# Smaller groups in the opening norm, a block-wise norm at the end of an FFN stage, and bias rows placed amid the sums

**Profiler page.** How to read it: one execution, slowest core, us unless ns; L and a number is a source line. 1 busy time by engine, 2 the same in 40 slices (tenths; PEclk the granted TensorE clock), 3 DMA queues, 4 the chain that set the end, 5 groups by cost and what they waited for, 6 DMA issues and landing times. The chain is left out here.

```text
span 3376.6 us, 76185 instructions
## 1 busy us (share of the span) xinstructions
PE 3209.5 (95%) x32272; PEld 1567.8 (46%) x32272; DVE 2158.8 (64%) x3596; ACT 1519.3 (45%) x3484; POOL 126.4 (4%) x458
## 2 busy tenths in 40 slices
PE   8999999996889999999999999999999869999999
PEld 4444444443444444545444454554445434444443
DVE  2454425426789888888878888898898535441541
ACT  2221102104566766676676577567667532110110
POOL 0000000000000000000000000000000000000000
PEclk9999999997999999999999999999999769999999
DMA  3022322113111111021111111111211022232121
GB/s 121 0 87 62 87 81 57 56 57 103 39 31 43 36 62 43 27 83 40 44 48 49 61 33 58 40 41 39 71 42 40 5 93 71 64 87 81 57 55 69
DMA packets 97936, 191.09 MB, mean 57 GB/s; under 512 B 10312, under 2 KB 35656, under 8 KB 95296
## 3 DMA queue, kind: packets, MB, share of 16 engines
q1 hardware_dynamic: 97600, 186.22, 18.0%
HBM read 171.25 MB, written 14.94 MB: 55 GB/s over the span
## 5 line engine op out<-in xcount | busy, mean ns | idle before, releaser
L1748 PE MATMUL psum<-dl_xt,dl_wqkv 128*128 128x512 f32 x1536 | 762.6, 620 | 9.7 <-DVE dl_qkv L1380 9.7
L1380 DVE SCALAR_TENSOR_TENSOR dl_qkv<-psum,dl_par,dl_qkv 128x511 f32<-128x511 f32 (+2 forms) x576 | 428.7, 744 | 36.8 <-ACT dl_tails L1212 27.8
L520 PE MATMUL psum<-xnt_sb,wmats 128*128 128x512 f32 x896 | 408.9, 593 | 1.1 <-DVE f_partial L788 1.1
L1748 PEld LDWEIGHTS psum<-dl_xt,dl_wqkv 128*128 128x128 f32 x1536 | 262.7, 190 | 265.2 <-issue 229.1
L520 PE MATMUL psum<-f_token_sums,wmats 128*128 128x512 f32 x672 | 306.8, 592 | 0.0
L788 DVE TENSOR_TENSOR f_partial<-f_partial,psum 128x512 f32<-128x512 f32 x112 | 76.9, 687 | 311.4 <-PE psum L520 310.0
L520 PEld LDWEIGHTS psum<-xnt_sb,wmats 128*128 128x128 f32 x896 | 169.1, 190 | 214.1 <-issue 207.9
L1755 PE MATMUL psum<-dl_wo,dl_sg 128*128 128x512 f32 x512 | 256.4, 620 | 0.4 <-DVE dl_sg L1585 0.4
L671 ACT ACTIVATE f_partial<-psum 128x512 f32<-128x512 f32 x32 | 19.1, 597 | 510.5 <-PE psum L520 510.5
L1208 ACT ACTIVATE dl_qkv<-psum,dl_par 128x512 f32<-128x512 f32 x192 | 148.9, 776 | 179.5 <-PE psum L1748 177.9
L576 PE MATMUL psum<-f_wdown,f_hidden_b 128*128 128x512 f32 x512 | 221.7, 593 | 3.4 <-DVE x_sb L811 3.4
(11 more groups left out here) (237 smaller groups left out, 4796.3 us busy)
## 6 DMA issues: line engine op xcount, KB each, us to landing
dl_wqkv<-in_dw_qkv SPq DMA_DIRECT2D x192, 256.0 KB, 2.7
f_wdown<-in_wdowns SPq DMA_DIRECT2D x64, 512.0 KB, 3.3
wmats<-in_wmats SPq DMA_DIRECT2D x56, 512.0 KB, 3.4
dl_wo<-in_dwo SPq DMA_DIRECT2D x16, 1024.0 KB, 5.3
f_weights_b<-f_weights_by_expert SPq DMA_DIRECT2D x24, 512.0 KB, 8.9
x_sb<-in_x SPq DMA_DIRECT2D x4, 1024.0 KB, 9.2
x_after_experts<-x_sb SPq DMA_DIRECT2D x16, 256.0 KB, 2.4
dl_wfb<-in_dwfb SPq DMA_DIRECT2D x16, 256.0 KB, 3.0
```

What stands on the lines that cost most here:

```text
L520: ins = pe.matmul(ps[:, bank, :], wm[:, m % WRING, block, k, :], moving[:, k, :], start=(fresh and k == 0), stop=(last_of and k == 1), ski ...
L1380: tap_ = lambda dl: dve.scalar_tensor_tensor(y_[:, dl:TT], ps[:, bank, 0:TT - dl], par[:, h, 4 * a + 3 - dl:4 * a + 4 - dl], y_[:, dl:TT], ...
L1748: last = pe.matmul(ps[:, bank, :], wq[:, n % RING, m, :], xt[:, u // HG % 2, m, :], start=(m == 0), stop=(m == KC - 1))
```

**Old kernel.**

| what | value |
|---|---|
| time, median of 3 runs | 3374.71 us (3371.95 to 3380.33) |
| profiled execution, its own time | 3378.45 us |
| its span | 3376.6 us |
| TensorE busy | 3209.5 us, 95% |
| VectorE busy | 2158.8 us, 64% |
| ScalarE busy | 1519.3 us, 45% |
| first part of x issued, opening norm | 0.74 us |
| constants issued | 1.23 us |
| first part of x issued, second `norm_stage` | 2769.18 us |
| first instruction of TensorE in the stage after the first FFN | 775.15 us |

**Reference program.**

```python
x = x + attn_a(layernorm(x))       # 512 x 512 scores over features
x = x + ffn(layernorm(x))
x = x + attn_b(layernorm(x))       # delta rule, 16 heads, chunks
x = x + ffn(layernorm(x))

def layernorm(x):  return (x - mean(x)) / sqrt(var(x) + 1e-5)

def ffn(x):        # 6 routed experts and 2 shared ones, hidden width 256 each
    w = top-6 softmax weights of x @ Wg + bg
    h = silu(x @ Wgate[n] + bgate[n]) * (x @ Wup[n] + bup[n])
    routed = sum_n w[:, n] * (h @ Wdown[n] + bdown[n])
    return routed + silu(x @ Ws_up + bs_up) @ Ws_down + bs_down
```

**Patch.**

`norm_stage` without given statistics works in groups of 1, 1, 2, 4, 4 and 4 blocks instead of four groups of 4. Loads of x are cut in the same way, the constants are issued after the second load, and ScalarE takes the next group's root ahead of a copy instead of behind it. In `ffn_stage`, tiles after the first take their bias rows in the middle of the down sums, so that the last down products close the banks one by one: the first three banks signal each for itself, the fourth through `down_done`. The last tile of the first FFN stage is added, measured, rooted, normed and turned block by block.

```diff
-        size = 4 if meanvar is None else NT
-        groups = NT // size
+        ends = (1, 2, 4, 8, 12, 16) if meanvar is None else (NT,)
+        groups = len(ends)
+        bounds = [slice(a, b) for a, b in zip((0,) + ends[:-1], ends)]
...
-                    for q in range(4):
-                        sp.dma_start(x_sb[:, 4 * q:4 * q + 4, :], rows[:, 4 * q:4 * q + 4, :]).then_inc(x_in[q], 16)
-                        if q == 0 and constants_from is not None:
+                    for q, part in enumerate(bounds):
+                        sp.dma_start(x_sb[:, part, :], rows[:, part, :]).then_inc(x_in[q], 16)
+                        if q == 1 and constants_from is not None:
                             sp.dma_start(cst[:, :], constants_from).then_inc(const_in, 16)
...
                 for q in range(groups):
                     factors(q)
-                    for i in range(size * q, size * q + size):
+                    for i in range(bounds[q].start, bounds[q].stop):
                         normalize(i)
-                        if i == size * q + 1 and q + 1 < groups:
+                        if i == min(bounds[q].start + 1, bounds[q].stop - 1) and q + 1 < groups:
                             statistics(q + 1)
...
                 deviation(0)
+                q = 0
                 for i in range(NT):
                     b = i % 2
+                    if i == min(bounds[q].start + 1, bounds[q].stop - 1) and q + 1 < groups:
+                        deviation(q + 1)
+                    if i == bounds[q].stop - 1:
+                        q += 1
                     act.wait_ge(xn_read[b], i // 2 + 1)
                     act.activation(xnt[...], ps[...], ACT.Copy).then_inc(bank_free[b], 1)
-                    if i % size == 1 and i // size + 1 < groups:
-                        deviation(i // size + 1)
...
+                            ends = q >= GROUPS and g == GROUPS - 1 and c == HC - 1
                             last = pe.matmul(ps[:, 4 + i, :], hid[:, i * P:(i + 1) * P], wd[:, q % DRING, c, :],
-                                             start=(g == 0 and c == 0), stop=False)
+                                             start=(g == 0 and c == 0), stop=ends)
+                            if ends and i < 3:
+                                last.then_inc(acc_ps, 1)
...
                         down(p, 0, g - 1)
+                        if p > 0 and g == 4:
+                            bias(2 * p)
...
                     down(p, 0, GROUPS - 1)
-                    bias(2 * p)
+                    if p == 0:
+                        bias(0)
                     for g in range(GROUPS):
                         down(p, 1, g)
+                        if g == 3:
+                            bias(2 * p + 1)
...
-                    bias(2 * p + 1)
...
+                    for i in range(12, NT + 1):
+                        if i < NT:
+                            put_block(i)
+                            block_statistics(i)
+                        if i > 12:
+                            factors(i - 10, i - 1, i)
+                            normalize(i - 1)
```

More of the change, by code:

```diff
@@ L139, in norm_stage @@
         bank_free = [sem(tag + f"bank_free{b}") for b in range(2)]
-        x_in = [sem(tag + f"x_in{q}") for q in range(4)]
         const_in = sem(tag + "const_in")
         stored = sem(tag + "stored")
-        size = 4 if meanvar is None else NT
-        groups = NT // size
+        ends = (1, 2, 4, 8, 12, 16) if meanvar is None else (NT,)
+        groups = len(ends)
+        bounds = [slice(a, b) for a, b in zip((0,) + ends[:-1], ends)]
+        x_in = [sem(tag + f"x_in{q}") for q in range(groups)]
         with nc.Block() as block:
@@ L179, in factors @@
                 def factors(q):
-                    part = slice(size * q, size * q + size)
+                    part = bounds[q]
                     dve.wait_ge(std_ready, q + 1)
@@ L584, in bias @@
                         rows = slice(32 * i, 32 * i + NR + 1)
-                        pe.matmul(ps[:, 4 + i, :], wt[rows, e, :], bd[rows, :], start=False, stop=True).then_inc(acc_ps, 1)
+                        ins = pe.matmul(ps[:, 4 + i, :], wt[rows, e, :], bd[rows, :], start=False, stop=(e == 0))
+                        if e == 0:
+                            ins.then_inc(acc_ps, 1)
                 def turn_logits():
@@ L693, in _ @@
                 if normed_to is not None:
[L694 to L697, removed]
+                    deviation(8, 12)
+                    for i in range(8, 12):
+                        take_x(i)
+                    deviation(12, 13)
+                    for i in range(13, NT):
+                        deviation(i, i + 1)
+                        take_x(i - 1)
+                    take_x(NT - 1)
             @block.vector
@@ L806, in hide, with put_block, block_statistics @@
                         dve.tensor_tensor(h, h, act_g[:, c, side], ALU.mult).then_inc(hidden, 1)
+                def put_block(i):
+                    if i < 4:
+                        dve.wait_ge(acc_ps, i + 1)
+                    elif i % 4 < 3:
+                        dve.wait_ge(acc_ps, 4 + 3 * (i // 4 - 1) + i % 4 + 1)
+                    else:
+                        dve.wait_ge(down_done, GROUPS * (i // 4 + 1))
+                    dve.tensor_tensor(x_sb[:, i, :], ps[:, 4 + i % 4, :], x_sb[:, i, :], ALU.add).then_inc(acc_read, 1)
                 def put_out(e):
                     for i in range(4 * e, 4 * e + 4):
-                        dve.wait_ge(acc_ps, i + 1)
-                        dve.tensor_tensor(x_sb[:, i, :], ps[:, 4 + i % 4, :], x_sb[:, i, :], ALU.add).then_inc(acc_read, 1)
+                        put_block(i)
                 def statistics(e):
                     for i in range(4 * e, 4 * e + 4):
-                        dve.wait_ge(acc_read, i + 1)
-                        step(dve.bn_stats(st[:, i, :], x_sb[:, i, :]))
-                        dve.bn_aggr(mv[:, i, :], st[:, i, :]).then_inc(var_ready, 1)
+                        block_statistics(i)
+                def block_statistics(i):
+                    dve.wait_ge(acc_read, i + 1)
+                    step(dve.bn_stats(st[:, i, :], x_sb[:, i, :]))
+                    dve.bn_aggr(mv[:, i, :], st[:, i, :]).then_inc(var_ready, 1)
                 def factors(n, first, end):
@@ L903, in _ @@
                         normalize(i)
[L904 to L909, removed]
+                if normed_to is None:
+                    put_out(2 * PAIRS - 1)
+                else:
+                    for i in range(12, NT + 1):
+                        if i < NT:
+                            put_block(i)
+                            block_statistics(i)
+                        if i > 12:
+                            factors(i - 10, i - 1, i)
+                            normalize(i - 1)
 def main_job(k, sl):
```

**Outcome.** The kernel needs nearly the same time, 0.41% less.

| what | before | after |
|---|---|---|
| median time | 3378.18 us (3371.95 to 3380.33, 5 runs) | 3362.95 us (3359.56 to 3366.40, 5 runs) |
| profiled execution, its own time | 3378.45 us | 3366.16 us |
| its span | 3376.6 us | 3364.4 us |
| TensorE busy | 3209.5 us | 3209.8 us |

The ratio of the runs is 0.9959, 95% interval 0.9948 to 0.9970: 13.9 us off 3378.18. The time lies in the predicted range, 1.6 us under the predicted 3364.5. In the experiments three executions stand far apart (3848.94 us of the kernel before, 7580.71 and 8043.92 us of changed ones) and are left out of the ratios, while one of 3418.11 us of the kernel before is in them.

The account below looks back on a forecast made before the run. TensorE, busy 95% of the span, was taken to bound each stage's body, with gains only at stage edges and waits. Terms 3.6 + 0.3 + 2.8 + 1.7 + 1.8 = 10.2 us gave 3364.5 us, range 3359.5 to 3370.5.

Parts of the forecast that it names:

- Opening norm: Start of the kernel: TensorE would start near 8.4 instead of 12.03, released by the constants; gain 3.6 us.
- the chain of 2.7 us: Opening of the kernel: ScalarE's table load at 9.30 to TensorE's start at 12.03, claimed to stay at 2.7 us.
- Second norm stage: Norm before the second FFN, paced by VectorE: first block 2.5 us sooner, three small groups cost 0.8 us each; gain 0.3 us.
- End of the first FFN stage and the wait between its tiles: First FFN: adds start 2.5 us sooner, last turn and copy end near 767, 2.8 us; fewer waits for adds between tiles.
- Second FFN stage: Second FFN: fewer 0.9 us waits between tiles; three of four last adds hide behind the last products, 1.8 us.
- Bias rows: Down sums of the FFN tiles: bias rows cost TensorE the same 1.1 us wherever they are.
- The slower outcome that was named: FFN tiles: bias matmuls break TensorE's pipeline, 1 us for each of six; late loads, colder TensorE; near 3378 us; slower 0.04.

**Why the prediction was right, and where its terms were off.**

The kernel became faster by about 14 us of 3378 (ratio 0.9959, interval 0.9948 to 0.9970), where 10.2 us were forecast. That the time itself came within 1.6 us of the forecast is in part luck: the forecast set out from the median of three runs of the kernel before, 3374.71 us, and five runs of it have 3378.18, so that a gain put 3.7 us too small was taken from a level 3.5 us too low. The main cause is the shortening of four stretches in which TensorE or the end of the kernel waits for VectorE or a load: 4.7 + 3.6 + 1.1 + 2.5 = 11.9 us by the traces, with TensorE's busy time unchanged (3209.5 and 3209.8 us). For these sums traces are set against each other in which the clock behaved alike, as far as they could be paired. It was also tested by halves: the new norm stage alone gave 5.9 us between medians and 5.6 us by stage, the FFN changes alone 9.2 us between medians and 6.1 by stage.

- **Opening norm, forecast 3.6 us, measured 4.7.** This is the term that was mis-sized. The step that failed: the chain of 2.7 us from ScalarE's table load to TensorE's start would stay whole, and begin when the constants have landed. The constants landed at 5.85, about as estimated (5.4 to 5.8), but the table load of 1.28 us did not wait for them. It ran from 4.36, behind the statistics of the first block, and was over when they landed; behind the constants stood only root, factors and norm, 1.4 us. TensorE started at 7.26 instead of 12.03, and its Gram products (the norm's first use on TensorE) then ran without a gap as forecast. Where the clock did not fall at the start of the attention stage, the first router product of the first FFN comes at 178.0 to 179.8 us, and with the old norm stage at 182.9 to 184.1 (mean 4.65 us less; the 179.8 holds 0.5 us of added filler products), and at 180.69 against 185.47 where the clock fell (4.8 us).
- **Second norm stage, forecast 0.3 us, measured 1.1** (31.58 to 31.77 us with the old, 30.23 to 30.71 with the new norm stage). The mechanism held: the first block's statistics started 2.64 us after the first issue instead of 5.66, 3.0 us sooner, and roots and factors of the small groups ate 1.9 us of that. The forecast had 2.5 us sooner, and with three groups at 0.8 us each some 2.2 us eaten: both of its terms were off by a few tenths, to the same side.
- **End of the first FFN stage and the wait between its tiles, forecast 2.8 + 0.85, measured 3.6.** Right, and VectorE's work on the last tile took the 9.6 us that were forecast (752.30 to 761.87). The experiments show what the gain is made of. Bias rows amid the sums and early adds alone gave 2.5 us in this stage, the block-wise norm alone 0.0, and the two together 3.6. The block-wise norm takes VectorE 10.7 us from first add to last turn, hardly less than the old order's 10.9; it only pays when the first bank closes while TensorE still works on the others.
- **Second FFN stage, forecast 0.85 + 1.8, measured 2.5.** Right. Three of the four last adds run behind the last down products, and one of two waits between tiles is gone.
- **Bias rows, forecast at the same price anywhere.** Right: 1.11 us at the end of a tile, 1.07 amid the sums, by the chain of waits below. The slower outcome that was named, a break of the pipeline on both sides, did not come.

In the chain of waits of the kernel before, a tile of the second FFN stage that closes with its bias rows, and the next tile:

```profile
3312.57 1.11 PE psum L585 x8
3313.67 0.68 DVE x_sb L811
3314.49 55.17 PE psum L576 x128
```

After the change, bias rows amid the down products of the last tile; no add stands in the chain until the last one:

```profile
3331.81 1.07 PE psum L592 x8
3332.88 27.68 PE psum L581 x64
3360.58 0.69 DVE x_sb L832
```

What the prediction's sum left out is TensorE's granted clock, which it named only as a part of a slower outcome. The same stage code differs from trace to trace by amounts as large as a term of its sum: 1.7 us in the second FFN stage, with a granted clock of 0.83 or 1.00 in its first 10 us; about 1.5 us in the attention stage (eight products in 5.1 instead of 3.6 us); up to 9 us in the delta stage (1982.8 to 1992.0 us), whose code was not touched. In the trace of the kernel before and the first one of the change, 2.2 us of the 4.8 gained at TensorE's start were left at the first router product. The fall of the clock at the start of the attention stage took 1.5 of the rest, and the slower first Gram products 1.0 (the second block's turn began 7.61 us after TensorE's start, and 6.63 before the change). The delta stage gave 2.6 us that the change did not ask for.

Open: the ratio of the runs says 13.9 us, and in a repeat of the same kernel 16.9 us (ratio 0.9950, interval 0.9938 to 0.9963); the stages' sum says 11.9. The clocks of the single executions bear on the difference. Over 29 executions of kernels with the full FFN change (bias rows amid the sums, early adds and block-wise norm) the mean granted clock is 0.9774, over 44 of the kernel before 0.9752, those above 3400 us left out of both; and within every kernel an execution whose clock is higher by 0.001 is 1.6 to 2.4 us shorter. From these numbers an estimate of 4 to 5 us goes with the higher clock, as much as the difference. How much of it is already in the stages' sum, and whether the change brings the higher clock about, no run shows. Three of four traces with the full FFN change have a delta stage of 1983 to 1986 us, all four without it 1988 to 1991, but the fourth of the first kind has 1992. Whether the change shortens the delta stage as a rule, by the moment at which it starts, was not settled, nor was anything tried that moves only that moment.

**What to carry to other kernels.**

Ask of a finer-grained pipeline what it waits for first: a tile's norm taken block by block gave nothing while its four banks closed together, and 1.1 us more once they closed one by one, so the producer's order had to change before the consumer's. When an early piece is released by several things, price them side by side and not in a row: the table load and the constants overlapped. And where single executions differ by more than the terms in dispute, compare the lengths of stages with the same clock in the traces, and add those up.

**What the runs showed of the hardware.**

The granted clock fell to 0.50, the 1.2 GHz level, behind gaps of TensorE of 2.17 and 2.48 us in two traces, and stayed at 1.00 (2.4 GHz) behind gaps of 2.18 to 2.49 us at the same place in five others, each time after some 40 us of unbroken work. The fall lasted 3.4 us: in the trace of the change the clock of the stretches from 53 us is 0.93, three times 0.50, and 0.87, which puts it from 53.86 to 57.26 us. The Trainium skill, "TensorE: Matmul & The Clock Gate", section "What's actually happening", says that the chip's look at TensorE's activity is free-running and does not start anew with a kernel, so that the place of a change of clock varies from run to run; these traces agree with it.

A first load of 256 KB landed 2.6 us after its issue (0.73 to 3.36). The Trainium skill, "DMA: Bandwidth & Descriptors", section "Anatomy of one DMA — SWDGE (gpsimd) path", gives about 2 us and bytes at 436 GB/s, by which an estimate is 2.6 us; the trace agrees, although SyncE issued this one. The constants, 195.5 KB in third place, took 4.2 us.

The four bias matmuls of seven rows each, placed at row offsets 0, 32, 64 and 96, took 1.07 to 1.14 us together, while one of their MATMUL records is given as 0.64 us and there are eight: they overlap.
